# A vision tower with experts: four strided transfers per group for moving expert results

### What does this kernel compute?

```python
# 16 images, 37 tokens of width 256; E=32 experts, K=8 tokens picked by each, H=1024
logits = einsum('bsd,ed->bse', x, gate_w) + gate_b
probs = softmax(logits, axis=-2)
vals, idx = top_k(probs over s, K)                     # per image and expert
tok = take_along_axis(x, idx)
merged = einsum('bked,bke->bed', tok, vals)            # one row per image and expert
h = einsum('bei,eih->beh', concat(merged, 1), w1)      # w1: 32 x 257 x 1024
h = gelu(h)
o = einsum('bej,ejo->beo', concat(h, 1), w2)           # w2: 32 x 1025 x 256
out_tok = einsum('beo,bke->bkeo', o, vals)
out = zeros.at[idx].add(out_tok)
```

### What was edited?

The 16 rows of an expert no longer lie in partitions 32j to 32j+15, but four at a time in partitions 32j+8q to 32j+8q+3 (q from 0 to 3); the rows between hold zeros on the way in. With that the four images of all quarters and experts that go to one block of `o_all` stand at one step of eight partitions, and one transfer takes them for four experts. The product with w1 therefore takes 32 columns of `stage` per expert where it took 16, `stage` is twice as wide and is zeroed once by GpSimd, and the constants that spread a group's bias and weights are laid out accordingly.

```diff
--- before.py
+++ after.py
@@ -55,12 +55,12 @@
 T_CLS = T_GB + 1
 T_CONST = T_CLS + 2 * TD
 TABLES = T_CONST + 3
-SELW = 128 + 12
+SELW = 128 + 24
 SELS = 128 + 2 * SELW
 
 HID0, GELU0, THE0, O0, OE0, MOVED0 = 3, 2, 2, 1, 1, 16
 FIRST = (32, 16)
-MOVES = 64 * GE
+MOVES = 64
 
 
 def vit_tower(nc, x, tokw, tables, posr, wd, wup, wvo, w1, w2, sel, out):
@@ -149,7 +149,7 @@
         pm_last = r_ht[:, 0:2 * B * S].rearrange("p (k n) -> p k n", k=2)
         bias1 = r_av[0:GE, 0:2 * HID].rearrange("p (g n) -> p g n", g=2)
         bias2 = r_av[0:GE, 2048:2048 + 2 * D].rearrange("p (g n) -> p g n", g=2)
-        stage = r_av[:, 2560:2816].rearrange("p (g c e b) -> p g c e b", g=2, c=2, e=GE)
+        stage = r_av[:, 2560:3072].rearrange("p (g n) -> p g n", g=2)
         hg = r_p[:, 0:HID]
         hT = r_p[:, 1024:2048].rearrange("p (k n) -> p k n", k=8)
         o_sb = r_ot[:, 0:2 * D].rearrange("p (g n) -> p g n", g=2)
@@ -416,6 +416,7 @@
             pool.memset(r_lo[:, 1024:2048], 0.0).then_inc(s_oz, 1)
             pool.wait_ge(s_oz, 1)
             rsqrt(6, r1[:, 3:6], nv3[:, 3:6])
+            pool.memset(stage, 0.0).then_inc(s_oz, 1)
 
             pool.wait_ge(s_ahead, 16)
             pool.wait_ge(s_w1a, 1)
@@ -1015,7 +1016,7 @@
                     for k in range(4):
                         half = k % 2
                         for q in range(2):
-                            first = 12 - 4 * (2 * half + q)
+                            first = 24 - 8 * (2 * half + q)
                             last = mm(bank[4 + k][:, q * Q4:(q + 1) * Q4], last_sel[k // 2][:, first:first + 128],
                                       pm_q(half, q), start=True, stop=True)
                         last.then_inc(s_rep, 1)
@@ -1024,7 +1025,7 @@
                     pe.wait_ge(s_w1[g][c], 16 * it + FIRST[g])
                     for n in range(2):
                         for j in range(GE):
-                            last = mm(bank[n][32 * j:32 * j + B, :], stage[:, g, c, j, :],
+                            last = mm(bank[n][32 * j:32 * j + 32, :], stage[:, g, 128 * c + 32 * j:128 * c + 32 * j + 32],
                                       w1_ring[:, GE * g + j, c * HID + n * 512:c * HID + (n + 1) * 512],
                                       start=False, stop=(c == 1), skip_group_check=True)
                         if c == 1:
@@ -1409,7 +1410,9 @@
             def stage_tokens(it, g):
 
                 dve.wait_ge(s_hid, 4 * it + 2 * g - 2 + HID0)
-                v.tensor_copy(stage[:, g, :, :, :], mT[:, :, bass.ds(it * SLOTS + GE * g, GE), :]).then_inc(s_stage, 1)
+                v.tensor_copy(stage[:, g, :].rearrange("p (c n i) -> p c n i", c=2, i=8)[:, :, :, 0:4],
+                              mT[:, :, bass.ds(it * SLOTS + GE * g, GE), :].rearrange("p c e (q i) -> p c (e q) i", q=4)
+                              ).then_inc(s_stage, 1)
 
             def group(it, g, turn=None):
                 if turn == 6:
@@ -1430,6 +1433,7 @@
                 dve.wait_ge(s_o, 2 * it + g + 1 + O0)
                 v.tensor_copy(o_sb[:, g, :], bank[3][:, 0:D]).then_inc(s_oe, 1)
 
+            dve.wait_ge(s_oz, 2)
             stage_tokens(0, 0)
             with dve.Fori(0, NG // 2 - 1) as it:
                 for g in range(2):
@@ -1448,10 +1452,9 @@
 
     g = gr % 2
     act.wait_ge(s_oe, gr + 1 + OE0)
-    for j in range(GE):
-        for i in range(4):
-            row = 32 * i + GE * gr + j
-            act.dma_start(o_all[row:row + 1, :, :], o_sb[32 * j + i:32 * j + B:4, g, :]).then_inc(s_ob[g], 16)
+    for i in range(4):
+        row = 32 * i + GE * gr
+        act.dma_start(o_all[row:row + GE, :, :], o_sb[i:128:8, g, :]).then_inc(s_ob[g], 16)
 
 
 def rope_table():
@@ -1508,11 +1511,11 @@
 
     sel = np.zeros((128, SELS), np.float32)
     for j in range(GE):
-        sel[j, 32 * j:32 * j + B] = 1.0
+        sel[j, 32 * j:32 * j + 32] = (np.arange(32) % 8) < 4
         for k in range(2):
             e = E - (2 - k) * GE + j
             for i in range(4):
-                sel[32 * i + e, 128 + SELW * k + 12 + 32 * j + i] = 1.0
+                sel[32 * i + e, 128 + SELW * k + 24 + 32 * j + i] = 1.0
     tables = np.concatenate([
         np.eye(128, dtype=np.float32), a["L0_ffn_gate_w"].T.reshape(2, 128, E).transpose(1, 0, 2).reshape(128, 2 * E),
         rope_table(), a["L0_attn_ln_scale"].reshape(2, 128).T, a["L0_attn_ln_bias"].reshape(2, 128).T,
```

### What does the profiler show before the change?

One profiled execution on the slowest core, in us unless ns is written; L12 is line 12 of the kernel. 1 busy time (PEld: TensorE's weight loads), 2 busy tenths in 40 slices (PEclk: granted clock), 3 DMA queues, 4 the chain that ended last, 5 costly groups with the idle time before them and its releaser, 6 DMA issues.

```text
span 334.4 us, 5256 instructions
## 1 busy us (share of the span) xinstructions
PE 266.2 (80%) x2112; PEld 150.6 (45%) x2112; DVE 111.8 (33%) x248; ACT 69.0 (21%) x138; POOL 62.6 (19%) x75
## 2 busy tenths in 40 slices
PE   0569769999787997998799489395893975969985
PEld 0546435566555654455654244242432433535452
DVE  7875453799656026204411010010100101200012
ACT  4457603212434423221130000100001001010010
POOL 7112765699322002000040000000000000000000
PEclk9999997999969997699999859879587696896999
DMA  7996500000003998003319999999999999990002
GB/s 263 423 407 260 189 2 0 0 3 2 2 0 125 413 409 336 1 2 103 153 22 335 366 401 365 401 409 404 405 401 406 368 344 390 403 391 31 2 2 79
DMA packets 20037, 75.37 MB, mean 225 GB/s; under 512 B 1265, under 2 KB 2065, under 8 KB 19761
## 3 DMA queue, kind: packets, MB, share of 16 engines
q1 hardware_dynamic: 19248, 74.71, 58.5%
q10 hardware_dynamic: 768, 0.39, 0.4%
HBM read 74.05 MB, written 0.66 MB: 223 GB/s over the span
## 4 chain that ended last, share of the span: by engine, by line
PE 50%; ACTq 17%; DVE 15%; ACT 7%; POOL 6%; issue 4%; DVEq 0%; POOLq 0%
ACTq L1454 17%; PE psum L1053 12%; PE psum L805 6%; PE psum L1044 5%; PE psum L819 3%; PE psum L664 3%; PE psum L1047 2%; PE psum L796 2%; PE psum L742 2%; PE psum L1027 2%; POOL w_ring L386 2%; ACT r_p L650 2%; DVE w_ring L1190 2%; PE psum L763 2%; DVE r_p L1425 2%
## 5 line engine op out<-in xcount | busy, mean ns | idle before, releaser
L1425 DVE COPY r_p<-psum 128x512 f32<-128x512 f32 x16 | 11.1, 692 | 94.0 <-PE psum L1044 94.0
L1044 PE MATMUL psum<-tab,r_p 128*128 128x128 f32 x64 | 15.4, 383 | 32.5 <-ACT r_p L650 25.9
L1053 PE MATMUL psum<-w_ring,r_p 128*32 128x256 f32 x512 | 40.8, 487 | 0.0
L650 ACT ACTIVATE r_p<-psum 128x512 f32<-128x512 f32 x16 | 8.9, 595 | 141.3 <-issue 118.8
L1027 PE MATMUL psum<-w_ring,r_av 128*16 128x512 f32 x256 | 29.2, 594 | 0.0
L1053 PEld LDWEIGHTS psum<-w_ring,r_p 128*32 128x32 f32 x512 | 19.0, 138 | 22.1 <-issue 13.1
L664 PEld LDWEIGHTS psum<-tab 128*128 128x128 f32 x184 | 23.5, 203 | 9.3 <-issue 9.0
L664 PE MATMUL psum<-tab 128*128 128x128 f32 x184 | 26.2, 295 | 1.4 <-DVE small L1115 1.4
L1044 PEld LDWEIGHTS psum<-tab,r_p 128*128 128x128 f32 x64 | 10.3, 204 | 36.2 <-ACT r_p L650 17.1
L1190 DVE TENSOR_TENSOR w_ring<-psum,tab 128x592 f32<-128x592 f32 x24 | 18.2, 771 | 14.0 <-PE psum L742 13.9
L805 PE MATMUL psum<-r_ot,r_av 128*128 128x296 f32 x64 | 20.8, 454 | 1.7 <-ACT r_ot L550 1.7
(11 more groups left out here) (160 smaller groups left out, 328.9 us busy)
## 6 DMA issues: line engine op xcount, KB each, us to landing
w_ring<-in_w SPq DMA_DIRECT2D x27, 2048.0 KB, 13.9
w_ring<-in_w SPq DMA_DIRECT2D x4, 1536.0 KB, 18.8
w_ring<-in_w SPq DMA_DIRECT2D x4, 512.0 KB, 10.5
r_z<-in_w SPq DMA_DIRECT2D x1, 2048.0 KB, 8.1
r_av<-in_x SPq DMA_DIRECT2D x4, 384.0 KB, 4.3
w_ring<-in_wup SPq DMA_DIRECT2D x1, 1536.0 KB, 10.7
r_av<-in_wvo SPq DMA_DIRECT2D x1, 1536.0 KB, 6.7
r_lo<-r_ot ACTq DMA_DIRECT2D x96, 4.0 KB
```

The costliest lines, as they stand in the source:

```text
L1044: last = tr(bank[2][:, (k % 4) * 128:(k % 4 + 1) * 128], hg[:, k:HID:8], ident[:, :])
L1053: last = mm(bank[3][32 * j:32 * j + 32, 0:D], hT[:, k, 32 * j:32 * j + 32], w2_ring[:, GE * g + j, k * D:(k + 1) * D], start=False, stop=( ...
L1425: v.tensor_copy(hT[:, 4 * k:4 * k + 4, :].rearrange("p k n -> p (k n)"), bank[2][:, :]).then_inc(s_the, 1)
```

### How fast was the old version?

| | before |
|---|---|
| median of 3 runs | 334.64 us (332.53 to 337.62) |
| the profiled execution | 336.14 us, its span 334.4 us |
| mean granted TensorE clock | 0.892 of full speed |
| busy: PE, PEld | 266.2 us (80%), 150.6 us (45%) |
| busy: DVE, ACT, POOL | 111.8 us (33%), 69.0 us (21%), 62.6 us (19%) |
| read from device memory | 74.05 MB, 223 GB/s over the span |
| chain that ended last | PE 50%, ACT's queue 17%, DVE 15%, ACT 7%, POOL 6% |
| transfers from `o_sb` to `o_all` | 96 of 4.0 KB each |

### What was predicted before the run?

Issues ahead of the GELU were taken to bound the kernel, afterwards the weight loads: last landing near 298 us, last product's second half ending near 300, 6.5 to the span's end gives 306.5, plus 2.5: 309 us, from 302 to 318.

### Did it help?

The edit saved 4.9% of the run time.

After the change the kernel takes 317.26 us, the median of four executions (314.97 to 318.98), beside 336.13 us for the kernel before in the same sessions: a ratio of 0.9506 (95% interval 0.9371 to 0.9642). The profiled execution took 314.97 us, with a span of 313.2 and a mean granted clock of 0.935.

The account below looks back on a forecast made before the run.

Parts of the forecast that it names:

- What bounded the loop: Expert-group loop: sixteen issues 0.61 us apart precede the GELU in ScalarE's queue; removing twelve frees 7.3 us of queue per group.
- The pace of computation without them: Per expert group: some 4.5 us of 20.6 leave the path, so computation could go at about 16 us.
- What is won is the lag behind the loads: Loop and its end: loads still need 20.6 us per group and set the rhythm; only computation's lag behind them is won.
- The last landing near 298 us: End of the weight loads: last landing moves from near 301.5 us to near 298, stretches winning 2 and 1 to 2 us.
- imperfect pacing: Allowance of 2.5 us added to the 306.5 us reckoned for the span's end.
- The rival that an issue costs by its rows: ScalarE's queue: four issues of sixteen rows take the same 9.7 us, kernel stays at 334 us; chance of within 2%: 0.05.

### Why was the prediction right in direction and mechanism, and 8 us too low?

The forecast was 309 us, from 302 to 318; the measured 317.26 is at the upper edge. Carried over to the 334.64 us from which the forecast started, the ratio of 0.9506 gives 318.1.

**What bounded the loop: right.** The prediction said that sixteen issues ahead of the GELU held each group, and that twelve of them would go. With only the sixteen transfers put back, in the new row order, the kernel took 335.0 us, as much as before (ratio 1.0036); with the old rows and all 96 transfers, but their issue put behind the GELU, it took 311.91 us. That is the main cause of the 19 us: not the number of transfers and not the row order, but 9.7 us of issuing in ScalarE's program ahead of an operation that TensorE waits for.

**The pace of computation without them: faster than estimated.** Some 16 us per group was estimated from TensorE's 15.23 busy us, which stood at a mean granted clock of 0.83; 13.2 us was measured. Before, TensorE stood idle for 4.9 us before it could turn the hidden rows, its granted clock then read 0.50 from 214.3 to 221.0 us, the lower of its two levels, 1.2 GHz, and the 64 products with w2, the first 2.6 us of them in that stretch, took 4.92 us. In the lines of the timeline, start and duration stand in front, and in brackets the idle time before and what ended it; the line of the stretch ends with granted clock, DMA share and GB/s.

```profile
214.34 1.11 PE L1044 MATMUL psum<-tab,r_p 128*128 128x128 f32 x4 [4.92 <-ACT r_p L650]
218.44 4.92 PE L1053 MATMUL psum<-w_ring,r_p 128*32 128x256 f32 x64
```

```profile
214.30:221.00 6.70, 5.87 (x35) 3.11 (x39) 1.52 (x3) 0.00 (x0) 0.00 (x0) 0.50 1.02 400
```

After, with the wait gone, the granted clock is 1.00 over such a group, TensorE is 12.35 of 13.20 us busy, and the same products take 3.66 us.

```profile
216.33 3.66 PE L1054 MATMUL psum<-w_ring,r_p 128*32 128x256 f32 x64
```

The error didn't reach the end, since from about 220 us on the loads set the pace.

**What is won is the lag behind the loads: right.** Before, the last group's product began 20.6 us after the last landing (324.28 and 303.7 us); after, its second half begins 0.1 us after it (304.74 and 304.6). The time from the last landing to the span's end was forecast at 8.5 us and measured at 8.6.

**The last landing near 298 us: wrong, it was at 304.6, and this is the step that failed.** It stood on two readings of a mean rate. The last landing before was put at 301.5 us from a stretch's mean GB/s; the completions say 303.7, 2.2 us later. And 3 to 4 us were to be won because the loads would run without gaps at 405 GB/s, 20.6 us a group. They won nothing, and the landing came 0.9 us later still: two groups at their pace took 21.60 and 22.50 us, and from the issue of the third group's weights (the first half of its w1 is loaded earlier) to the last landing the loads took 130.3 us before and 131.7 after. What the runs show in place of gaps that close is four engines that lag. A load is done when the slowest of its sixteen DMA engines is done (the last half product began 0.1 us behind the last completion), and four of them also carry every move, which leaves them some 4 us behind by 262 us (twelve were done with half of the sixth group's w2 by 257.3 us, these four from 261.0 to 262.0); up to then the moves' packets took some 4.3 us of each of the four, an estimate from their 1.1% of sixteen engines' time between 165 and 262 us. It was so before too (twelve by 257.6, the last at 260.6), but then computation was far behind and no one waited. With the moves left out the loads took 127.4 us, 2.9 less than before and so most of the gain that was forecast, and the kernel 307.31; with half of each row left out, 128.7 and 312.63; with the same bytes confined to two engines, exactly two were late, by 7 us, and the loads took 134.4 us, though the kernel's time (317.16) didn't grow. These spans of the loads come from one execution of each kernel. SyncE's waits for earlier loads to land, near the end, looked like the cause, with the loads at 233 GB/s from 260 to 265 us; with those waits taken out the dip was gone, the last landing at 305.2 and the time 316.98 us.

The Trainium skill, "DMA: Bandwidth & Descriptors", section "Why a DMA increments its semaphore by 16 and not by 1", states that a transfer issued by ScalarE or SyncE runs on the largest number of engines up to 16 that divides, on both sides, the size of the slowest dimension that is longer than one, and on the lowest-numbered ones. The traces agree as far as they show: a destination of four partitions made four engines late and one of two partitions made two late, by more the further the loop had come, and before, with a destination of one partition and four blocks in it, four were late as well; which numbers they have no trace here shows.

**The rest of the sum.** The 8.3 us between 309 and 317.26 are 6.6 of the last landing (2.2, 3.5 and 0.9 as above), 0.1 behind it, 1.8 between a span and the time of its execution (314.97 against 313.2), which the sum left out, and 2.3 because the profiled execution was the fastest of its four, less the 2.5 that had been added for imperfect pacing. That this addition took up part of the miss is luck: it was not reckoned from the lag of any engine.

**The rival that an issue costs by its rows: fell.** Four issues of sixteen rows took 2.31 us, 0.58 each, what an issue of four rows took before.

What stays open: the kernel without moves is 10 us faster than the change, of which its trace places 4.3; and the median of the kernel with the moves behind the GELU is 5 us below the change's, of which its trace places 1.7, though its moves carry the same bytes and make four engines late as well. So how much of the kernel's time the late engines cost is not settled.

### What carries over to other kernels?

Look at what stands in an engine's program ahead of an operation that others wait for: an issue cost that engine 0.6 us here, with 4 KB and with 16 KB alike, and moving the issues behind the operation was worth at least as much here as cutting their number by four. Before a gain is reckoned as "the other stream now sets the pace", read when that stream's last piece really lands, from its completions and not from a mean rate. Small transfers over a few DMA engines are not free beside a stream that uses all sixteen: here they made a load as late as the engines that it shared with them, by 2.5 to 7 us.

### What did the runs show of the hardware that was not expected?

An issue of a transfer on ScalarE's queue took 0.58 us with four rows (4 KB) and with sixteen (16 KB). A load's completions on sixteen engines can lie 6.4 us apart (255.6 to 262.0), and four engines then hold it up; 0.39 MB of moves beside some 48 MB of loads was enough for that. The mean DMA share hid it: it read 1.03 from 219.9 to 241.5 us while four engines fell behind, and showed it only in the dip to 0.67 from 260 to 265 us, when the other twelve had little left to do.
